# Ten ring slots of b loaded in part under the projection, and their tails issued by the projection's own queue

**Trace summary.** One profiled execution on the slowest core, in us unless ns is written; L12 is line 12 of the kernel. 1 busy time (PEld: TensorE's weight loads), 2 busy tenths in 40 slices (PEclk: granted clock), 3 DMA queues, 4 the chain that ended last, 5 costly groups with the idle time before them and its releaser, 6 DMA issues. The chain is left out here.

```text
span 1102.0 us, 18675 instructions; the slowest of 8 cores (1088.2 to 1102.0 us)
## 1 busy us (share of the span) xinstructions
PE 945.8 (86%) x5114; PEld 714.6 (65%) x5114; DVE 744.3 (68%) x1995; ACT 758.4 (69%) x1651; POOL 724.8 (66%) x774
## 2 busy tenths in 40 slices
PE   3999999999999999999999957565665656999993
PEld 1899998888888888888888822222222225888882
DVE  6887788999999999999999511111111114799997
ACT  1688789999999999999999912112121221488886
POOL 2877756888898888888898822222222234688885
PEclk8999999999999999999999977889888886999997
DMA  9577778999999999899997879999999988637743
GB/s 278 142 198 194 214 198 223 266 297 261 305 302 289 264 302 286 287 293 299 279 284 261 253 237 323 309 312 317 312 311 317 309 269 266 240 128 233 230 167 121
DMA packets 85141, 285.92 MB, mean 259 GB/s; under 512 B 9264, under 2 KB 34352, under 8 KB 75952
## 3 DMA queue, kind: packets, MB, share of 16 engines
q1 hardware_dynamic: 85040, 284.73, 84.2%
HBM read 180.88 MB, written 103.81 MB: 258 GB/s over the span
## 5 line engine op out<-in xcount | busy, mean ns | idle before, releaser
L622 POOL TENSOR_TENSOR gated_b<-linear,gate 128x512 f32<-128x512 f32 x192 | 248.3, 1293 | 95.6 <-ACT linear L565 65.4
L853 PE MATMUL ps_x<-incoming,a_turned 128*48 128x384 f32 x768 | 166.9, 579 | 104.7 <-DMA incoming<-b_scratch 104.6
L452 DVE TENSOR_TENSOR zt_low<-ps_zt,zt_high 128x512 fp32r<-128x512 f32 x288 | 197.9, 687 | 50.9 <-ACT zt_high L553 50.3
L425 DVE BATCH_NORM_STATS2 stats<-incoming 128x6 f32<-128x256 f32 x576 | 224.9, 425 | 3.3 <-DMA incoming<-z_all 3.3
L605 POOL TENSOR_TENSOR zn<-incoming,rstd 128x384 f32<-128x384 f32 x252 | 205.1, 828 | 0.0
L829 POOL TENSOR_TENSOR square_sum<-square_sum,x_square 112x384 f32<-112x384 f32 x64 | 63.8, 997 | 205.0 <-ACT x_square L819 204.7
L853 PEld LDWEIGHTS ps_x<-incoming,a_turned 128*48 128x48 f32 x768 | 60.4, 139 | 211.0 <-issue 201.4
L804 DVE TENSOR_TENSOR raw_weights<-ps_x,raw_weights 112x384 f32<-112x384 f32 x64 | 35.7, 557 | 230.8 <-ACT x_square L819 230.8
L559 ACT ACTIVATE gate<-ps_gate,bgb_col 128x512 f32<-128x512 f32 x267 | 185.5, 695 | 7.4 <-PE ps_gate L676 2.9
L817 ACT ACTIVATE x_out<-ps_x 112x384 f32<-112x384 f32 x64 | 31.5, 492 | 218.4 <-DMA x_scratch<-x_out 199.3
L668 PE MATMUL ps_zt<-identity,zn 128*128 128x128 f32 x1152 | 173.2, 273 | 8.9 <-POOL zn L616 8.9
(11 more groups left out here) (163 smaller groups left out, 1808.3 us busy)
## 6 DMA issues: line engine op xcount, KB each, us to landing
incoming<-z_all SPq DMA_DIRECT2D x144, 512.0 KB, 9.3
b_scratch<-gated_b SPq DMA_DIRECT2D x71, 1024.0 KB, 7.5
incoming<-b_scratch SPq DMA_DIRECT2D x122, 576.0 KB, 13.5
gate_scratch<-own_gates SPq DMA_DIRECT2D x36, 256.0 KB, 3.5
x_scratch<-x_out SPq DMA_DIRECT2D x128, 72.0 KB, 10.9
fxt<-x_scratch SPq DMA_DIRECT2D x12, 768.0 KB, 8.2
fgate<-gate_scratch SPq DMA_DIRECT2D x12, 768.0 KB, 9.5
fz<-z_rows SPq DMA_DIRECT2D x12, 768.0 KB, 10.6
```

Of the source, the lines that this page charges most:

```text
L425: dve.bn_stats(stats[s % STATS_RING][:, ((g % STATS_G) * GT + t) // 2, :], z_tiles(g)[:, t:t + 2].rearrange("p t c -> p c t")).then_inc(me ...
L452: dve.tensor_tensor(zt_low[g % zt_ring][:], ps_zt[g % turned_ring][:], zt_high[g % zt_ring][:].bitcast(F32), ALU.subtract).then_inc(low_do ...
L622: pool.tensor_tensor(to, linear[of_pool(g) % linear_slots][:], gate[g % gate_slots][:], ALU.mult)\
L853: last = pe.matmul(ps_x[m % x_ring][e * HALF_P:e * HALF_P + R, 0:L], at[:, n, d], b_raw[d % B_RING][:, n * L:(n + 1) * L], start=n == 0, s ...
```

**Starting point.**

| what | value |
|---|---|
| median of 3 runs (lowest) | 1097.07 us (1096.51) |
| the profiled execution's own time | 1103.9 us |
| its span on the slowest core (core 7) | 1102.0 us |
| spans of the 8 cores | 1088.2 to 1102.0 us |
| PE busy | 945.8 us (86%) |
| the triangle's matmuls (L853), first and last start | 644.2 and 906.2 us |
| their idle time ahead, put down to loads of b | 104.6 us |
| HBM read, written | 180.88 MB, 103.81 MB |

**Computes.**

```python
# x: (384, 384, 128), float32; L = 384 rows and columns, D = 128 channels
z_n = layernorm(z)
a = linear(z_n, Wa, ba) * sigmoid(linear(z_n, Wga, bga))
b = linear(z_n, Wb, bb) * sigmoid(linear(z_n, Wgb, bgb))
x = einsum('bijd,bjkd->bikd', a, b)          # per channel d: (384 x 384) @ (384 x 384)
x = layernorm(x)
z = z + linear(x, Wo, bo) * sigmoid(linear(z_n, Wgo, bgo))
# second layer, row by row on z: left, right, gate, their product, W_out, layernorm
```

**Modification.** All ten slots, not six, get their first 112 partitions while the projection runs: slots 6 and 7 are issued behind the store of batch 69, slots 8 and 9 behind that of batch 70, ahead of the four stores of the last batch. The tails, now ten, are issued at the end of SyncE's part of `project`, once the last store has landed, and no longer at the start of `triangle`. The four whole loads of slots 6 to 9 there are gone.

```diff
-B_EARLY = 6
 B_RING = LOAD_RING * LOAD_G * GT * D // (LB * L)
+B_EARLY = B_RING
...
             wait_stored(batches - 1)
             sp.wait_ge(last_stored, 16 * BATCH_G)
+            for d in range(B_EARLY):
+                sp.dma_start(b_slot(incoming, d)[EARLY_P:], b_channels(b_dram)[d, EARLY_P:]).then_inc(b_loaded[d], 16)
             for k in range(OWN_SLOTS):
                 sp.wait_ge(gate0_stored[k], 16 * len(range(k, GROUPS_OWN, OWN_SLOTS)))
...
-            for d in range(B_EARLY):
-                sp.dma_start(b_raw[d][EARLY_P:], b_view[d, EARLY_P:]).then_inc(b_loaded[d], 16)
-            for d in range(B_EARLY, B_RING):
-                load_b(d)
             for m in range(pairs):
                 for d in range(PAIR * m, PAIR * (m + 1)):
                     if d + B_RING < D:
```

**Estimate beforehand.** DMA transfers (314 GB/s, share 100%) were taken as the bound. Last stores 1.8 us and tails' issue 4.4 us move pair 0 from 648.3 to 654.5, slot 10 to 655.5 against 653.5: about 2 us slower, 1099 us, range 1093 to 1103.

**Outcome.** The kernel needs nearly the same time, 0.34% more.

The changed kernel takes 1099.9 us (median) against 1097.07: the ratio is 1.0034, with a 95% interval of 1.0023 to 1.0045. That is 0.0034 x 1097 = 3.7 us more. The profiled execution took 1102.88 us, with a span of 1100.8 us on its slowest core, core 3; lines from `triangle` on are numbered two lower than before (L853 is L851), and the tails are now issued at L399.

A forecast was written before the change was run, and what follows sets the result against it.

The forecast's parts named there:

- the sum: Start of the triangle: pair 0 done at 654.5 us, slot 10 flows near 655.5 against 653.5, about 2 us later.
- The tails ahead of the barrier: End of SyncE's part of the projection: ten tails issued before the barrier at 0.44 us each, 4.4 us later.
- The last stores: End of the projection: two early parts (1.03 MB, 3.3 us) queue ahead, idle DMA absorbs about half, 1.8 us later.
- the load of slot 10: Start of the triangle: it needs pair 0 multiplied (654.5 us) and flows near 655.5, against 653.5 in the kernel before.
- some 5 us of slack: Behind the barrier, kernel before: six tails and four loads (2.8 MB), slot 10 flows near 653.5, pair 0 done at 648.3.
- The 2.06 MB moved under the projection: Loads taken from behind the barrier to under the projection: 2.06 MB at 314 GB/s, 6.6 us removed.

**Why the prediction was right, and which of its terms was too small.**

The forecast was 1099 us, a little slower, within 1093 to 1103; measured were 1099.9 us, 3.7 us slower by the ratio where the sum said 2.

**The main cause.** The change fills all ten slots of b early, but makes the first pair of channels (pair 0) late in two ways, by ten issues ahead of the barrier and by two early parts ahead of the last stores. Until that pair has freed a slot the DMA engines have nothing to do. On the profiled slowest core their share is 0.02 from 650 to 657 us, in a stage that they otherwise bound at a share of 100%, and as a mean of the eight cores their idle time from 630 to 670 us is 11.1 us against 8.0. That the two delays are what is paid for is shown by taking both out: with the tails behind the barrier and the two parts behind the stores the ratio to the kernel before falls from 1.0034 to 0.9989 (0.9973 to 1.0006), and the loss is gone. That such a delay costs only where nothing is left to transfer is supported by one run: the kernel before with its six tails issued ahead of the barrier, its barrier 2.2 us later, takes the same time (ratio 1.0000, 0.9991 to 1.0010), as four whole loads still stand in the queue. Holding the first pair back by two more clearings of the banks (about 5 us) cost 4.7 us in the changed kernel (2.0 to 7.4) and 2.2 us in the kernel before (1.0 to 3.3), which points the same way but isn't clear of noise.

**The tails ahead of the barrier.** The forecast said that SyncE would reach the barrier 4.4 us later, by ten issues of 0.44 us. The profile shows 4.46 us. With the tails put back behind the barrier and all else as changed, the ratio falls from 1.0034 to 1.0007, which is 3.0 us (1.2 to 4.7): clearing the banks then runs beside the issues.

**The last stores.** The forecast said that the two last early parts, 1.03 MB ahead of the last stores, would delay them by 1.8 us, half of their 3.3 us, since the DMA engines were idle for a third of that window. This term was mis-sized: the wait for the last store grew from 2.6 to 6.8 us (mean of the cores), by 4.2 us. SyncE came to that wait about 1 us earlier in that execution, so the store itself landed 3.2 us later (639.9 to 643.1 us). The idle share was read from the kernel before, but the parts of slots 6 and 7 already use some of that time: with the parts of slots 8 and 9 behind the stores, the DMA engines' share from 630 to 632 us was 0.89 as a mean of the cores, where it was 0.17 before. And on the slowest core the mix of stores and loads ran at 285 GB/s, not 314. In the kernel after the window from 632 to 640 us is at a share of 0.99. With the last two parts behind the stores, the wait is 2.5 us again and the ratio 1.0016, 2.0 us less (0.2 to 3.7). The page "DMA: Bandwidth & Descriptors" of the Trainium skill says, under "Queues, rings and completion order", that each DMA engine takes the descriptors of a queue in the order of its ring. The trace agrees: 6.8 us with the two parts ahead of the last stores, 2.5 us with them behind.

**The sum.** Both delays make the clearing begin 7.7 us later. Pair 0 comes 7.1 us later (647.7 to 654.8), where the forecast had 6.2: 2.4 us more for the last stores (4.2 against 1.8), less 0.8 us since the projection ended earlier in that execution and less 0.7 us since pair 0 no longer waits for its tails. The forecast let the load of slot 10, the first that needs a freed slot, start 1 us after pair 0, against 653.5 us in the kernel before. By that sum it now starts about 3 us later instead of 2, and 3.7 (2.5 to 4.9) was measured. The forecast also let the kernel before run out of transfers all at once at 653.5 us, which gave pair 0 (648.3 us) some 5 us of slack. Holding pair 0 back there by 4.6 us cost 2.2 (1.0 to 3.3), so the slack is estimated at 2.4 us (1.3 to 3.6), and in that run the DMA share was only 0.81 from 651 to 655 us, as a mean of the cores. So there the engines run dry in part from 651 us. By that slack a pair that is 7.1 us late would cost 4.7 us, within the measured interval too; how much of the 3.7 us comes from this step wasn't measured by itself.

**Where the gain went.** The 2.06 MB moved under the projection would be 6.6 us at 314 GB/s. They did leave the stretch behind the barrier, and it became idle instead. With both delays undone the kernel is 4.9 us faster than the changed one and 1.2 us faster than before, an interval (0.9973 to 1.0006) that holds no change: the tails then wait behind the last two parts, 7.0 us from issue to landing instead of 3.6. That these 7.0 us are what eats the gain is argued from the trace and not shown: an order of transfers that avoids both waits wasn't tried.

**What stays open.** With only the last parts moved the time fell by 2.0 us, though the last store came 4.3 us earlier. And the kernel with both delays undone isn't the one with the earliest pair 0: ScalarE reads that pair at 652.5 us, 0.8 us later than with only the parts moved (651.7), and the kernel is 3.0 us faster than that one (0.8 to 5.2). A later first pair therefore doesn't account for every kernel here; what else sets their times wasn't found.

**What to carry to other kernels.**

In a stage bound by transfers through a ring, once preloading has filled the ring the first consumer sets when transfers go on. So whatever delays that consumer (issues ahead of a barrier, bytes ahead of what it needs in the queue) has to be counted against the bytes saved. Here 2.06 MB moved ahead, 6.6 us by the rate of the stream, brought no gain. Before a preload is sized, compare the moment at which the queue would run empty with the moment at which the first slot comes free. And idle DMA time read from the kernel before can be spent once: the first transfers that are moved into it use it up for the next.

**What the runs showed of the hardware.**

A tail moves the bytes of 16 partitions slowly. In the changed kernel, from 645 to 650 us, when hardly anything but tails is under way, the DMA share is 0.90 at 137 GB/s, against 321 GB/s at a share of 100% in the stream of loads to 128 partitions. That is 137 / 0.90 = 152 GB/s of busy time, about half, so ten tails of 74 KB keep the DMA engines busy for 0.74 MB / 152 GB/s = 4.9 us. The page "SBUF — State Buffer" of the Trainium skill says, under "Door 1: The DMA port swizzle", that the rate hangs on how many of SBUF's 16 DMA ports the partitions reach, which by its table is four for the last 16. The trace agrees in direction and not in size: four of 16 ports would be a quarter of the rate, and about half was measured. It doesn't show the ports themselves.

The order of stores and loads in the queue changed the rate of a window, but no loss by it is shown. With the last two parts ahead of the last stores (the changed kernel) the window from 632 to 640 us moved 282 GB/s at a DMA share of 0.96, as a mean of the eight cores; with them behind the last stores and the tails behind the barrier it moved 313 GB/s at 0.94. The two windows hold different transfers, as the first ends before the last stores are through. From 630 to 644 us the two kernels moved about the same for each microsecond in which the DMA engines were busy: 3.65 MB in 11.8 us (310 GB/s) and 3.92 MB in 13.2 us (296 GB/s). The profile of a single execution each stands behind this.
